# Sorted-token loads ahead of spare pads and weights, scatters without a drain between batches, and output row numbers worked out inside the first routed blocks

## The chip, the cores and the metric

The kernel runs on one core of a Trainium2 chip. The metric is the device time of one launch in microseconds (us). The profile speaks of the engines PE (TensorE), DVE (VectorE), ACT (ScalarE) and POOL (GpSimd), and of SP (SyncE), which here only issues DMAs.

## The reference

One transformer layer over 8 batches of 256 tokens, 512 wide: a cross attention on a context with all but the 54 highest scores masked out, and a mixture of 16 experts, 6 of them for each token, beside a shared expert. Cut to what matters here:

```python
x = x + xattn(layernorm(x), W_qkv, W_o, ..., ctx, ctx, clip_k=54)
h = layernorm(x)
scores = softmax(h @ gate_w.T)
topk_w, topk_ids = top_k(scores, 6)
topk_w = topk_w / (topk_w.sum(-1, keepdims=True) + 1e-20)
combine = einsum('tk,tke->te', topk_w, one_hot(topk_ids, 16))
for e in range(16):                      # lax.scan in the reference
    g, u = split(h @ w13[e].T, 2)        # 352 wide each
    out += combine[:, e:e+1] * ((silu(g) * u) @ w2[e].T)
g, u = split(h @ sw13.T, 2)              # shared expert, 704 wide each
x = x + out + (silu(g) * u) @ sw2.T
```

## The kernel before

Each fp32 matrix product is done as three products of rounded parts (high by high, high by low, low by high). So each operand is split into a high part, which ACT or POOL copies, and a low part, which DVE or POOL subtracts. The high and low parts of weights lie in `slots`, which has room for three sets.

The program has three stages. In the **attention stage** a software pipeline (`iteration(i)` on each engine) takes the 8 batches through attention, the router and, for four batches, the first half of the shared expert. For each batch DVE works out `idx`, the row in the DRAM buffer `sorted_dram` for each of a token's six choices (`positions`), and POOL sends the token rows there with 12 indirect DMAs (`scatter`, L1677: two tiles of 128 tokens, six choices each). Each expert has a region of `sorted_dram`; SP writes a block of zeros behind the last row of each region (L538, the 16 pads), and three more behind the last one (L540, the spare pads), for blocks that belong to no expert.

In the **block stage** TensorE goes through blocks of 128 token rows. A block n is transposed (`block_transpose`, L758), taken through gate and up (`gate_up`, L770), its hidden rows are transposed (`hidden_transpose`, L780) and taken through the down product (`down`, L793). The order on TensorE is a software pipeline, written out by hand: transpose block n+1, transpose the hidden rows of n-1, gate and up of n, down of n-1. Blocks 0 to 7 (`bridge`) are shared-expert blocks on tokens that lie in order. Block 8 is the first routed one: its tokens come from `sorted_dram`, and so its load (`load_sorted`, L553, issued by SP) waits until all scatters and all pads have landed. Sixteen blocks with the second half of the shared expert end the stage. They add to `acc`, where POOL has gathered the routed results (L1796) by `rows_y`.

On DVE each block has `front(n)` (low part of the tokens of n+1, low part of the hidden rows of n-1, both L1162, and the product of silu and up for block n, L1454), then `add_tile` or `take_y` for block n-1, and in routed blocks `keep_weight` (L1473), which copies the block's column of router weights. TensorE's down of block n-1 waits for the low part of the hidden rows of n-1. All of DVE's work is in program order.

`rows_y`, the output row of each choice in `y_dram`, is worked out on DVE in two halves (L1585 to L1592). Each half is four instructions: a comparison over 128x720, a product over 128x720, a sum to 128x48 and an addition. Only the gathers, far later, read the result. In the code before, both halves stand after block 5's front.

Weights: a set of 4352 columns is loaded to `raw` and split into a slot. Set 1 (expert 0) is split in pieces by ACT and DVE (L1488) during blocks 3 to 6. SP loads set 2 (expert 1) to `raw` when the fourth piece is done (L542 and L499). POOL splits this set and all later ones: a copy for the high part (L1752) and a subtraction for the low part (L1754, `raw` minus the high part, both in SBUF), and then loads the next set itself (L1736, L1739). Set 4 goes into the slot of expert 0 and its split waits for TensorE to be done with that expert.

What sets the order is thus each engine's program order with counting semaphores between them; no planner is at work. Before each batch's scatters POOL waits for its indices and, from the second batch on, until all scatters of the batch before have landed (`scattered`).

## Time and profile before

| | |
|---|---|
| time, median of 3 runs | 1222.86 us (1221.92 to 1222.93) |
| time of the profiled execution | 1221.69 us |
| its span, first to last instruction | 1220.1 us |
| mean granted TensorE clock | 0.968 of full speed |
| PE busy | 1135.0 us, 93% |
| DVE busy | 563.3 us, 46% |
| POOL busy | 577.6 us, 47% |
| ACT busy | 324.1 us, 27% |

The profiled execution is within 0.1% of the median, so sums over its trace can be set against the median. Times in the trace count from the first instruction. The attention stage ends at about 300 us, blocks 0 to 7 run until about 380 us, the routed blocks until about 1100 us, the last sixteen to the end. A row of a timeline gives start, duration, engine, line, operation, output and inputs, how many instructions are merged in it, and in brackets how long the engine sat idle before it and what ended that.

### The profile page before, as it was taken

How to read it: one execution, taken by the hardware profiler on the slowest of the kernel's cores; microseconds unless marked ns; L12 is line 12 of the kernel's file. 1: busy time of each engine (PE TensorE's matmuls, PEld its weight loads, DVE VectorE, ACT ScalarE, POOL GpSimd, SP SyncE). 2: the span in 40 equal slices, each digit the busy share in tenths (PEclk: the TensorE clock that was granted, in tenths of full speed). 3: DMA queues.
4: the chain of work that ended last, by engine and by line, in shares of the span. 5: the costliest groups of instructions: out<-in, count | busy, mean ns of one | idle time of the engine just before them, and what ended most of it. 6: DMA issues, size and time to landing. Idle time of an engine off the chain costs nothing.

```text
span 1220.1 us, 24621 instructions
## 1 busy us (share of the span) xinstructions
PE 1135.0 (93%) x6862; PEld 1057.2 (87%) x6863; DVE 563.3 (46%) x1451; ACT 324.1 (27%) x603; POOL 577.6 (47%) x368
## 2 busy tenths in 40 slices
PE   4579989977977999999999999999999999999998
PEld 4579988866867999999999999999999998989997
DVE  5667867865562333333433333343333333333332
ACT  4434544422421222222222222222222222212221
POOL 3542356555656355144225225315588888563500
PEclk9889989978988999999999999999999999999999
DMA  7345468674884443344244243343397796794821
GB/s 294 120 178 209 145 253 311 258 295 172 296 325 161 154 150 119 115 144 158 78 150 146 82 158 125 103 149 116 125 265 201 180 267 148 167 211 100 194 78 51
DMA packets 92077, 212.04 MB, mean 174 GB/s; under 512 B 10512, under 2 KB 10512, under 8 KB 89472
## 3 DMA queue, kind: packets, MB, share of 16 engines
q1 hardware_dynamic: 65008, 127.91, 30.6%
q0 software_dynamic: 27024, 83.57, 24.8%
q8 instruction: 23, 0.38, 0.1%
q14 instruction: 22, 0.18, 0.0%
HBM read 114.30 MB, written 97.15 MB: 173 GB/s over the span
## 4 chain that ended last, share of the span: by engine, by line
PE 69%; POOL 2%; issue 1%; DMA 1%; DVE 0%; SPq 0%; ACT 0%; DVEq 0%
PE ps L770 39%; PE ps L793 21%; PE ps L758 5%; PE ps L780 3%; POOL sorted_dram L1677 2%; DMA sorted_dram<-xn_all,idx 1%; DMA arena<-sorted_dram 0%; DVE acc L1459 0%; DVE tail L1162 0%; ACT tail L944 0%; SPq L545 0%; SPq L553 0%; SPq L564 0%; SPq L565 0%; DVEq L1458 0%
## 5 line engine op out<-in xcount | busy, mean ns | idle before, releaser
L770 PE MATMUL ps<-slots,tail 128*128 (+1 forms) x3168 | 542.0, 326 | 0.0
L770 PEld LDWEIGHTS ps<-slots,tail 128*128 128x128 f32 x3168 | 507.4, 189 | 0.0
L793 PE MATMUL ps<-slots,tail 128*128 (+1 forms) x1188 | 295.1, 393 | 6.0 <-DVE tail L1162 6.0
L793 PEld LDWEIGHTS ps<-slots,tail 128*128 128x128 f32 x1188 | 220.1, 189 | 44.8 <-DVE tail L1162 7.0
L1454 DVE TENSOR_TENSOR arena<-arena,ps 128x352 f32<-128x352 f32 x132 | 68.8, 521 | 339.1 <-ACT arena L1034 339.0
L944 ACT ACTIVATE tail<-ps 128x512 fp32r<-128x512 f32 (+2 forms) x280 | 142.6, 558 | 306.9 <-PE ps L758 282.2
L1752 POOL CAST slots<-raw 128x4352 fp32r<-128x4352 f32 x16 | 62.9, 3932 | 307.4 <-PE ps L793 292.6
L1162 DVE TENSOR_TENSOR tail<-ps,tail 128x512 fp32r<-128x512 f32 (+2 forms) x280 | 167.9, 638 | 53.7 <-ACT tail L944 43.9
L1796 POOL DMA_INDIRECT acc<-y_dram,rows_y x96 | 148.8, 1550 | 68.6 <-DMA y_dram<-arena 37.8
L1034 ACT ACTIVATE arena<-ps 128x352 f32<-128x352 f32 x132 | 61.5, 466 | 419.2 <-PE ps L770 419.1
L1754 POOL TENSOR_TENSOR slots<-raw,slots 128x4352 fp32r<-128x4352 f32 x16 | 153.3, 9583 | 1.4
L1466 DVE TENSOR_SCALAR arena<-ps,weight 128x512 f32<-128x512 f32 x108 | 81.1, 751 | 130.4 <-PE ps L793 130.4
L1677 POOL DMA_INDIRECT sorted_dram<-xn_all,idx x72 | 74.2, 1031 | 44.8 <-issue 23.5
L758 PEld LDWEIGHTS ps<-ident,arena 128*128 128x128 f32 x528 | 64.9, 140 | 34.6 <-DMA arena<-sorted_dram 10.4
L758 PE MATMUL ps<-ident,arena 128*128 128x128 f32 x528 | 80.0, 274 | 15.1 <-DMA arena<-sorted_dram 9.7
L780 PE MATMUL ps<-ident,arena 128*128 128x128 f32 x396 | 65.2, 274 | 1.5 <-DVE arena L1454 1.5
L640 PE MATMUL ps<-slots 128*128 128x256 f32 x384 | 51.9, 296 | 12.3 <-DVE slots L1162 12.3
L640 PEld LDWEIGHTS ps<-slots 128*128 128x128 f32 x384 | 50.3, 204 | 13.7 <-DVE slots L1162 10.4
L678 PE MATMUL ps<-slots,tail 128*128 128x512 f32 x192 | 50.4, 423 | 9.2 <-DVE tail L1162 6.8
L678 PEld LDWEIGHTS ps<-slots,tail 128*128 128x128 f32 x192 | 39.0, 206 | 18.7 <-DVE tail L1162 7.5
L662 PE MATMUL ps<-tail,slots 128*128 128x256 f32 x192 | 34.7, 356 | 16.8 <-DVE tail L1162 16.8
L662 PEld LDWEIGHTS ps<-tail,slots 128*128 128x128 f32 x192 | 33.0, 264 | 19.4 <-DVE tail L1162 19.4
(168 smaller groups left out, 838.7 us busy)
## 6 DMA issues: line engine op xcount, KB each, us to landing
y_dram<-zeros SPq DMA_DIRECT2D x14, 2048.0 KB, 13.3
arena<-sorted_dram SPq DMA_DIRECT2D x108, 264.0 KB, 2.8
y_dram<-arena SPq DMA_DIRECT2D x108, 256.0 KB, 2.0
raw<-w POOLq DMA_DIRECT2D x14, 1408.0 KB
raw<-w POOLq DMA_DIRECT2D x28, 256.0 KB
arena<-xn_dram SPq DMA_DIRECT2D x24, 256.0 KB, 3.4
sorted_dram<-zeros SPq DMA_DIRECT2D x19, 264.0 KB, 3.2
acc<-x SPq DMA_DIRECT2D x8, 512.0 KB, 8.7
```

Of the source, the lines that this page charges most:

```text
L640: mm = pe.matmul(ps_qo[:, j, :], w, a, start=n == 0, stop=n == len(prods) - 1)
L678: mm = pe.matmul(ps_proj[t], o, w, start=n == 0, stop=n == len(prods) - 1)
L758: mm = pe.transpose(ps_bx[:, c, :], xb[j][:, c * P:(c + 1) * P], ident[:, :])
L770: mm = pe.matmul(bank, a[:, c, :], slots[:, bass.ds(off + at, INNER)], start=c == 0 and part == 0 and w == 0, stop=c == KC - 1 and part == 1)
L780: mm = pe.transpose(ps_ht[:, c, :], hid[:, c * P:(c + 1) * P], ident[:, :])
L793: mm = pe.matmul(ps_y[j % 2], a[:, c, :], slots[:, bass.ds(off + at, D)], start=c == 0 and part == 0 and w == 0, stop=c == HC - 1 and part ...
L944: act.activation(dst, src, ACT.Copy).then_inc(done, 1)
L1162: dve.tensor_tensor(dst, src, f32(high), ALU.subtract).then_inc(done, 1)
L1466: dve.tensor_scalar(ys[j % 2], ps_y[j % 2], weight[:, j:j + 1], None, ALU.mult).then_inc(y_taken, 1)
L1677: pool.indirect_dma_start(sorted_dram[:, :], bass.IndirectOffsetOnAxis(idx[:, 2 * b + t, k:k + 1], 0), rows_out[b % XN2S][:, t, :], None). ...
L1754: pool.tensor_tensor(slots[:, at + WSET:at + SLOT], raw[:, :], f32(slots[:, at:at + WSET]), ALU.subtract)\
L1796: pool.indirect_dma_start(acc[:, t, :], None, y_dram[:, :], bass.IndirectOffsetOnAxis(rows_y[:, t, k:k + 1], 0), compute_op=ALU.add)\
```

## The change

Three parts. **SP**: the three spare pads and the load of weight set 2 move behind the first four loads of sorted tokens; the spare pads get a semaphore of their own, `spare_padded`, which is awaited just before the blocks that may be spare. **POOL**: the wait for the scatters of the batch before is taken out. **DVE**: the eight instructions for `rows_y` move from behind block 5 into the first four routed blocks, two behind each `keep_weight`: comparison and product behind blocks 8 and 10, sum and addition behind blocks 9 and 11.

```diff
@@ semaphores @@
         padded = sem("padded")
+        spare_padded = sem("spare_padded")
@@ block.sync @@
             for e in range(EXPERTS):
                 row = sp.value_load(pad_tab[0:1, e:e + 1], min_val=e * REGION, max_val=e * REGION + TOKENS)
                 sp.dma_start(sorted_dram[bass.ds(row, P), :], zeros).then_inc(padded, 16)
-            for m in range(1, UNROLL):
-                sp.dma_start(sorted_dram[bass.ds(row + m * P, P), :], zeros).then_inc(padded, 16)
-            sp.wait_ge(w_ready, 1 + READY)
-            sp.dma_start(raw[:, 0:W13], w13_v[:, 1, :]).then_inc(set2_in, 16)
-            load_down(raw[:, W13:WSET], w2_v, 1, set2_in)
...
             sp.wait_ge(tables_ready, 1)
-            sp.wait_ge(padded, 16 * (EXPERTS + UNROLL - 1))
+            sp.wait_ge(padded, 16 * EXPERTS)
             sp.wait_ge(y_filled, 16 * 2 * FILLS)
             for s in range(XN2S):
                 sp.wait_ge(scattered[s], 16 * TPB * TOPK * len(range(s, BATCH, XN2S)))
@@
                 for j in range(UNROLL):
                     load_sorted(g * UNROLL + j, j, first=True)
 
+            sp.wait_ge(w_ready, 1 + READY)
+            sp.dma_start(raw[:, 0:W13], w13_v[:, 1, :]).then_inc(set2_in, 16)
+            load_down(raw[:, W13:WSET], w2_v, 1, set2_in)
+            for m in range(1, UNROLL):
+                sp.dma_start(sorted_dram[bass.ds(row + m * P, P), :], zeros).then_inc(spare_padded, 16)
+
...
             with sp.Fori(FIRST_ROUTED + 1, FIRST_SPARE) as g:
                 load_and_store(g)
+            sp.wait_ge(spare_padded, 16 * (UNROLL - 1))
             used = load_used(sp)
@@ block.vector @@
             add_tile(4, 0, INSIDE * TPB + 4)
-            half_t = TILES // 2
...
-            for half in range(2):
...
-                step.order()
-                step.did(dve.tensor_tensor(wide, part.unsqueeze(2).broadcast_to(shape),
-                                           blocks_m[:, 1:EXPERTS, 0].unsqueeze(1).broadcast_to(shape), ALU.is_ge))
-                step.order()
-                step.did(dve.tensor_tensor(wide, wide, skipped[:, 0:EXPERTS - 1].unsqueeze(1).broadcast_to(shape), ALU.mult))
-                step.order()
-                step.did(dve.tensor_reduce(shifts[half], wide, AX.X, ALU.add))
-                step.order()
-                dve.tensor_tensor(rows, part, shifts[half], ALU.add).then_inc(rows_y_ready, 1)
             for n in range(6, FIRST):
                 front(n, n % UNROLL)
                 if n == 6:
                     next_lo_piece(3)
                 add_tile(n - 1, n - 1, INSIDE * TPB + n - 1)
...
+            def output_rows(half, part):
...
+                step.order()
+                if part == 0:
+                    step.did(dve.tensor_tensor(wide, chosen_at.unsqueeze(2).broadcast_to(shape),
+                                               blocks_m[:, 1:EXPERTS, 0].unsqueeze(1).broadcast_to(shape), ALU.is_ge))
+                elif part == 1:
+                    step.did(dve.tensor_tensor(wide, wide, skipped[:, 0:EXPERTS - 1].unsqueeze(1).broadcast_to(shape), ALU.mult))
+                elif part == 2:
+                    step.did(dve.tensor_reduce(shifts[half], wide, AX.X, ALU.add))
+                else:
+                    dve.tensor_tensor(rows, chosen_at, shifts[half], ALU.add).then_inc(rows_y_ready, 1)
+
@@ block.vector, first routed group @@
                 keep_weight(n, j)
+                output_rows(j // 2, j % 2 * 2)
+                output_rows(j // 2, j % 2 * 2 + 1)
@@ block.gpsimd, scatter @@
                     pool.wait_ge(idx_ready, b + 1)
-                    if within(b - 1):
-                        pool.wait_ge(scattered[(b - 1) % XN2S], ((b - 1) // XN2S + 1) * (16 * TPB * TOPK))
                     pool.wait_ge(sel_ready, b + 1)
```

How DVE's instructions stand in the program, first before, from the end of block 5's work to block 6's two low parts (`x` is the scratch for the comparison, `tail` takes the low parts):

```order
L1488 TENSOR_TENSOR slots<-raw,slots 128x1088 [waits next_hi]
L1459 TENSOR_TENSOR acc<-ps,acc 128x512 [waits down_mm]
L1585 TENSOR_TENSOR x<-idx,blocks_m 128x720 [waits dve_step]
L1588 TENSOR_TENSOR x<-x,skipped 128x720 [waits dve_step]
L1590 TENSOR_REDUCE x<-x 128x48 [waits dve_step]
L1592 TENSOR_TENSOR rows_y<-idx,x 128x48 [waits dve_step]
L1585 TENSOR_TENSOR x<-idx,blocks_m 128x720 [waits dve_step]
L1588 TENSOR_TENSOR x<-x,skipped 128x720 [waits dve_step]
L1590 TENSOR_REDUCE x<-x 128x48 [waits dve_step]
L1592 TENSOR_TENSOR rows_y<-idx,x 128x48 [waits dve_step]
L1162 TENSOR_TENSOR tail<-ps,tail 128x512 [waits bx_hi]
L1162 TENSOR_TENSOR tail<-ps,tail 128x384 [waits ht_hi]
```

and after the change, from the weight column of block 8 to the end of the first half (lines of the changed kernel; its L1165, L1457, L1469 and L1476 are L1162, L1454, L1466 and L1473 before):

```order
L1476 COPY weight<-arena 128x1
L1595 TENSOR_TENSOR x<-idx,blocks_m 128x720 [waits dve_step]
L1598 TENSOR_TENSOR x<-x,skipped 128x720 [waits dve_step]
L1165 TENSOR_TENSOR tail<-ps,tail 128x512 [waits bx_hi]
L1165 TENSOR_TENSOR tail<-ps,tail 128x384 [waits ht_hi]
L1457 TENSOR_TENSOR arena<-arena,ps 128x352 [waits ht_mm,silu_ready]
L1469 TENSOR_SCALAR arena<-ps,weight 128x512 [waits weight_kept,down_mm]
L1473 TENSOR_LOAD ready_tab
L1473 ISA x2
L1476 ISA [waits y_taken,bx_hi]
L1476 COPY weight<-arena 128x1
L1600 TENSOR_REDUCE x<-x 128x48 [waits dve_step]
```

The eight instructions no longer stand between block 5 and block 6. Two of them now stand between the weight column of block 8 and the low parts that open block 9, and the others likewise behind blocks 9, 10 and 11.

On SP before, from the last pad to the first load of sorted tokens (`w` is a weight array, an ISA row with a wait is the semaphore wait of the DMA behind it):

```order
L538 DMA sorted_dram<-zeros 128x528
L540 ISA
L540 DMA sorted_dram<-zeros 128x528
...
L542 DMA raw<-w 128x2816 [waits w_ready]
L499 DMA raw<-w 128x512 x2
L499 DMA raw<-w 96x512
L565 UNCONDITIONAL_BRANCH [waits scattered0,scattered1,y_filled,scattered2,padded,tables_ready]
L545 TENSOR_LOAD row_tab
L545 ISA x2
L553 ISA [waits bx_mm]
L553 DMA arena<-sorted_dram 128x528
```

and after the change (L539 is the pad, L549 the load of sorted tokens, of which four stand in a row, L569 the spare pad):

```order
L539 DMA sorted_dram<-zeros 128x528
L561 UNCONDITIONAL_BRANCH [waits scattered0,scattered1,y_filled,scattered2,padded,tables_ready]
L541 TENSOR_LOAD row_tab
L541 ISA x2
L549 ISA [waits bx_mm]
L549 DMA arena<-sorted_dram 128x528
...
L566 DMA raw<-w 128x2816 [waits w_ready]
L500 DMA raw<-w 128x512 x2
L500 DMA raw<-w 96x512
L569 ISA
L569 DMA sorted_dram<-zeros 128x528
```

The weight load and the spare pads have moved from ahead of the wait for the scatters to behind the four loads that this wait holds back.

## Rows read from the trace of the kernel before

**Rows 1.** The page, busy time of TensorE: us, share of the span, instructions.
```profile
PE 1135.0 (93%) x6862; PEld 1057.2 (87%) x6863; DVE 563.3 (46%) x1451; ACT 324.1 (27%) x603; POOL 577.6 (47%) x368
```

**Rows 2.** Waits of TensorE in 300 to 480 us: waited for, us in total, times, longest.
```profile
PE ps L758 <- DMA arena<-sorted_dram: 9.7, 1, 9.7
PE ps L793 <- DVE tail L1162: 4.8, 1, 4.8
```

**Rows 3.** Timeline of TensorE: columns as told above.
```profile
358.39 4.21 PE L793 MATMUL ps<-slots,tail 128*128 128x512 f32 x9 [4.79 <-DVE tail L1162]
372.25 1.12 PE L758 MATMUL ps<-ident,arena 128*128 128x128 f32 x4 [9.66 <-DMA arena<-sorted_dram]
...
392.06 2.22 PE L793 MATMUL ps<-slots,tail 128*128 x9
...
405.39 2.21 PE L793 MATMUL ps<-slots,tail 128*128 x9
```

**Rows 4.** The chain that ended last, 361 to 373 us: start, us, what.
```profile
361.09 7.42 DMA sorted_dram<-xn_all,idx
...
369.46 2.75 DMA arena<-sorted_dram
```

**Rows 5.** Timeline of POOL, the scatters of the last two batches.
```profile
323.97 0.95 POOL L1677 DMA_INDIRECT sorted_dram<-xn_all,idx  x1 [3.27 <-DMA sorted_dram<-arena,idx]
...
334.19 1.99 POOL L1677 DMA_INDIRECT sorted_dram<-xn_all,idx  x1 [0.30 <-issue]
...
343.97 0.96 POOL L1677 DMA_INDIRECT sorted_dram<-xn_all,idx  x1 [3.99 <-issue]
...
358.81 1.98 POOL L1677 DMA_INDIRECT sorted_dram<-xn_all,idx  x1 [0.30 <-issue]
```

**Rows 6.** Line 1677 in 315 to 365 us, issue to landing.
```profile
DMA to landing us min/median/max: 2.8/4.4/8.7
```

**Rows 7.** Timeline of SP's DMA issues.
```profile
331.11 19.96 SPq L538 DMA_DIRECT2D sorted_dram<-zeros  x16
...
359.99 0.34 SPq L542 DMA_DIRECT2D raw<-w  x1
```

**Rows 8.** Timeline of DVE: row numbers, then the weight column of block 8.
```profile
350.27 1.44 DVE L1585 TENSOR_TENSOR x<-idx,blocks_m 128x720 f32<-128x720 int32 x1
351.75 0.91 DVE L1588 TENSOR_TENSOR x<-x,skipped 128x720 f32<-128x720 f32 x1
...
388.78 0.16 DVE L1473 COPY weight<-arena 128x1 f32 x1 [0.44 <-ACT tail L944]
388.85 1.15 DVE L1162 TENSOR_TENSOR tail<-ps,tail 128x512 fp32r<-128x512 f32 x2
```

**Rows 9.** Timeline of POOL: splits in the attention stage, then the first weight sets.
```profile
50.82 2.39 POOL L1645 TENSOR_TENSOR slots<-raw,slots 128x1024 fp32r<-128x1024 f32 x1
...
222.14 2.41 POOL L1645 TENSOR_TENSOR slots<-raw,slots 128x1024 fp32r<-128x1024 f32 x1
...
370.15 3.81 POOL L1752 CAST slots<-raw 128x4352 fp32r<-128x4352 f32 x1 [8.10 <-DMA raw<-w]
...
392.85 3.82 POOL L1752 CAST slots<-raw 128x4352 fp32r<-128x4352 f32 x1 [6.66 <-DMA raw<-w]
396.75 9.61 POOL L1754 TENSOR_TENSOR slots<-raw,slots 128x4352 fp32r<-128x4352 f32 x1
...
427.82 3.82 POOL L1752 CAST slots<-raw 128x4352 fp32r<-128x4352 f32 x1 [18.97 <-PE ps L793]
```

**Rows 10.** Timeline of DVE inside those two splits of the attention stage.
```profile
51.60 1.63 DVE L1223 TENSOR_TENSOR thr<-top,negmax 128x2 f32<-128x2 f32 x1
...
222.66 1.98 DVE L1298 TENSOR_TENSOR_SCAN run<-sel 128x32 f32<-128x32 bf16 x1
```

**Rows 11.** Line 1223, all eight: duration in ns, min/median/max.
```profile
L1223 DVE TENSOR_TENSOR thr<-top,negmax x8: 150/153/1632, 51.6 to 282.5; 128x2 f32<-128x2 f32 x8
```

**Rows 12.** Stretch: us, PE busy (instructions), granted TensorE clock, DMA share, GB/s.
```profile
358.40:360.40 2.00, 2.00 (x5) 0.50 0.44 173
```

More of the change, by code:

```diff
@@ L1577, in _ @@
             add_tile(4, 0, INSIDE * TPB + 4)
-            half_t = TILES // 2
-            wide = flat_x2[:, 0:half_t * TOPK * (EXPERTS - 1)].rearrange("p (r e) -> p r e", e=EXPERTS - 1)
-            shape = [P, half_t * TOPK, EXPERTS - 1]
-            for half in range(2):
-                part = idx[:, half * half_t:(half + 1) * half_t, :].rearrange("p t k -> p (t k)")
-                rows = rows_y[:, half * half_t:(half + 1) * half_t, :].rearrange("p t k -> p (t k)")
-                step.order()
-                step.did(dve.tensor_tensor(wide, part.unsqueeze(2).broadcast_to(shape),
-                                           blocks_m[:, 1:EXPERTS, 0].unsqueeze(1).broadcast_to(shape), ALU.is_ge))
-                step.order()
-                step.did(dve.tensor_tensor(wide, wide, skipped[:, 0:EXPERTS - 1].unsqueeze(1).broadcast_to(shape), ALU.mult))
-                step.order()
-                step.did(dve.tensor_reduce(shifts[half], wide, AX.X, ALU.add))
-                step.order()
-                dve.tensor_tensor(rows, part, shifts[half], ALU.add).then_inc(rows_y_ready, 1)
             for n in range(6, FIRST):
@@ L1597, in _ @@
                 add_tile(n - 1, n - 1, INSIDE * TPB + n - 1)
+            half_t = TILES // 2
+            wide = flat_x2[:, 0:half_t * TOPK * (EXPERTS - 1)].rearrange("p (r e) -> p r e", e=EXPERTS - 1)
+            shape = [P, half_t * TOPK, EXPERTS - 1]
+            def output_rows(half, part):
+                chosen_at = idx[:, half * half_t:(half + 1) * half_t, :].rearrange("p t k -> p (t k)")
+                rows = rows_y[:, half * half_t:(half + 1) * half_t, :].rearrange("p t k -> p (t k)")
+                step.order()
[8 more added lines that the diff above has]
+                    dve.tensor_tensor(rows, chosen_at, shifts[half], ALU.add).then_inc(rows_y_ready, 1)
             first = FIRST_ROUTED
```

## The prediction

> **What bounds the kernel now.** I read the page's busy times first: TensorE is busy for 93% of the span [rows 1], so only its gaps and the stretches at the low clock can be won. Then the waits of TensorE around the first routed block: only two are worth naming, 9.7 us for the load of sorted tokens and 4.8 us for a low part from DVE [rows 2]. The timeline puts the shorter one ahead of block 5's down, which starts at 358.39, and the longer one ahead of block 8's transpose at 372.25 [rows 3]. The shorter one is DVE's eight row-number instructions, which start at 350.27 [rows 8]. The chain of waits names what stood behind the longer: the last scatter, issued at 361.09, took 7.42 us to land; SP then needed 0.95 us to issue the load at 369.46, and it landed 2.75 us later [rows 4]. So the 4.8 us are hidden by the longer wait behind them: without them TensorE would be at block 8 by about 356 and wait for the same load. What sets the start of the routed blocks is the last scatter. From there on TensorE runs with a period of 6.66 us for a block (half of 392.06 to 405.39 [rows 3]), and all that is late on DVE in a block delays it.
>
> **The scatters.** POOL's two last batches start at 323.97 after 3.27 us of waiting for the batch before, and there is a hole of 3.99 us ahead of the row at 343.97 [rows 5]. Between other issues the hole is 0.30 us. The second hole gives 3.7 us. Of the first I take 2.5, since DVE has the indices only about then. Five of the 24 issues are long, 1.99 us at 334.19 the first and 1.98 us at 358.81 the last, against 0.96 us [rows 5]. Two of the five lie over the row-number comparison, which goes away from there (about 0.8 us each), and the last lies over the fourth weight piece of DVE, which will come after the last scatter (1.0 us); one more weight piece, which fell into the hole, will now meet a scatter (0.9 us lost). Sum: 2.5 + 3.7 + 1.6 + 1.0 - 0.9 = 7.9 us, so the last scatter is issued at 353.2.
>
> It took 7.42 us to land because SP's weight load went out at 359.99 [rows 7] and shared the DMA engines with it. The median of the scatters here is 4.4 us, between 2.8 and 8.7 [rows 6]. I take 4.4 us, since the pads, whose 16 issues go out from 331.11 over 19.96 us [rows 7], are over by then: landed at 357.6. With the 0.95 and 2.75 us from above, block 8 starts at 361.3 instead of 372.25: 10.9 us gained. With 2.8 or 8.7 us to land it would be 12.5 or 6.6 us.
>
> The three spare pads and the weight load cost SP nothing where they now stand: block 12's load waits for DVE anyway. But the weight load is now issued after four sorted loads. At 1.25 us for an issue with its table look-up (19.96 over 16 [rows 7]) that is 358.55 + 3.75 + 0.6 = 362.9. Before, the load was issued at 359.99 and POOL began the split at 370.15 [rows 7, 9], 10.2 us; without scatters in between I take 9: the split of set 2 begins at 371.9, where the bounds are 370 and 374. So POOL's split is later by 1.8 us while the blocks are earlier by 10.9.
>
> **The row numbers in their new place.** By their durations alone they nearly fit. A comparison and a product are 1.44 + 0.91 us [rows 8]. In block 8 they start when the weight column is done, 388.9 in the old time. The two low parts behind them (1.15 us) then end at 392.4 instead of 390.0, and TensorE wants them for block 8's down at 392.06 [rows 3, 8]: 0.4 us lost, and again in block 10. The sums and additions behind blocks 9 and 11 fit.
>
> What decides is what POOL does meanwhile. It splits weights, and its subtraction reads two operands from SBUF. DVE's comparison (`idx`, `blocks_m`), product and addition read two from SBUF as well; in the routed blocks before, every DVE instruction of size reads one of its inputs from PSUM. Rows with two SBUF inputs on DVE inside such a POOL subtraction are few, but they are plain: at 51.60 an addition over 128x2 took 1.63 us and ended at 53.23, and POOL's subtraction ran from 50.82 to 53.21; at 222.66 a scan over 32 took 1.98 us and ended at 224.64, POOL's ran from 222.14 to 224.55 [rows 9, 10]. The first has a median of 153 ns over its eight instances [rows 11]. So DVE stands still until POOL's instruction is over. Those POOL instructions took 2.4 us; the ones of a weight set take 9.61 us, behind a copy of 3.8 us [rows 9].
>
> In the new times: the copy of set 2 runs 371.9 to 375.7, the subtraction 375.8 to 385.4. Block 8's comparison wants to start at 388.9 - 10.9 = 378.0, in the middle of it. It starts at 385.4, comparison, product and low parts end at 385.4 + 1.44 + 0.04 + 0.91 + 1.15 = 389.0, and block 8's down, due at 392.06 - 10.9 = 381.2, is 7.8 us late. After a wait of 4.79 us the same nine matmuls took 4.21 us at a granted clock of 0.50, the lower level of 1.2 GHz, against 2.22 us [rows 3, 12]; so 2.0 us more.
>
> The next split starts 22.7 us after the first (392.85 less 370.15 [rows 9]), at 394.6, with its subtraction from 398.5 to 408.1. Block 9's addition comes at about 395.4, inside the copy, and waits some 3 us, of which 2.2 reach TensorE. Block 10's comparison would start at 388.9 + 13.3 - 10.9 + 9.8 + 2.2 = 403.3, again inside the subtraction. So block 10's down starts at 408.1 + 1.44 + 0.04 + 0.91 + 1.15 + 0.05 = 411.7, where it was at 405.39 before [rows 3]: 6.3 us late, and 2.0 us for the clock again. This no longer depends on the first stop: as long as block 10's comparison comes before 408.1, the end of POOL's second subtraction sets the time, and that hangs on SP's weight load. Block 11's addition is free, since POOL's next split waits for expert 0 to end, at 427.82 before [rows 9]. From here on all is shifted: blocks, stores, gathers and the tail wait for one another as before.
>
> **Sum.** 6.3 + 2.0 = 8.3 us slower: 1221.69 + 8.3 = 1230.0 against the profiled execution, which lies 1.2 us under the median; against the median 1231.2. Its own range is 1228 to 1234.5: the weight load's landing (370 to 374) and the scatter's (2.8 to 8.7 us) move it one for one, and the clock costs 1 to 3 us.
>
> The rows show DVE held for the rest of a POOL instruction of 2.4 us, not of one of 9.6 us. The Trainium skill says in "SBUF — State Buffer", section "Who interferes with whom", that a DVE instruction with two SBUF inputs contends with a GpSimd instruction that reads SBUF, and that the one issued second is blocked until the whole first instruction is over. By that rule the sum is the one above; if the port were given back after some 2 us, the longest hold that the rows show, it would be the second rival below.
>
> **Rivals.**
> First, DVE isn't held at all here, because the wide comparison is not the kind of instruction that was held (the held ones are tiny). For it: no row has such a wide one beside a POOL subtraction. Then the gain stands, 10.9 less 2 x 0.4 us: 1212.8. Chance 0.08.
>
> Second, the hold is bounded or met only once. Held for 2 us, block 8's low parts end at 383.6 instead of 381.2, 2.4 us late and 2.0 us for the clock, twice: -10.9 + 8.8 = -2.1 us, 1220.8. If only the first subtraction is met in full: 389.0 - 392.06 + 2.0 + 0.4 = -0.7 us, 1222.2. If only the second is met, the result is the forecast's. Against it: block 8's comparison lies 2.2 us behind the start of the first subtraction and 7.4 ahead of its end. Chance 0.08.
>
> Third, on the slower side still: the scatters land no earlier, since without pauses they and the pads crowd the DMA engines, or POOL's second subtraction gets in ahead of block 9's waiting addition. The first puts the weight load some 5 us later and with it all behind: +13 us. In the second the addition waits until 408.1, and block 9's down starts at 409.5 against 398.7: 10.8 + 2.0 + 0.4 = +13.2 us. Both 1236. It decides if the addition reaches DVE after 398.4. Chance 0.12.
>
> **How the numbers follow.** The forecast has 0.72. A change under 0.2% (2.4 us) can't be told from none. Faster: the first rival and over half of the second, 0.13. The same: the rest of it, 0.03. Slower: 0.84. The range for 8 times in 10 takes the forecast's own and the third rival: 1226 to 1237.
>
> **What would show it.** Right: last scatter issued near 353 and landed near 358; block 8's transpose near 361; the comparison of block 8 takes 7 to 9 us instead of 1.44 and ends just after POOL's subtraction; the same near 408; two new waits of TensorE's down for DVE's low part, 7.8 and about 6 us, with a granted clock of 0.50 behind each; the rest of the routed blocks as before, at 6.66 us. Wrong: a comparison of 1.4 us beside a running subtraction, or a weight set that lands so late that the comparison is through before the subtraction starts.

## The result, and the profile after

The changed kernel takes 1227.53 us in the median of 4 runs (1226.65 to 1229.28), beside 1222.39 us (1221.05 to 1222.93, 4 runs) for the kernel before on the same chip. The ratio is 1.005, with a 95% interval of 1.0035 to 1.0065: slower by 5.1 us. The forecast was 1231.2 us in a range of 1226 to 1237, so the sign and the range held, and the size was 3.7 us too large. The profiled execution has a span of 1226.0 us, 5.9 us more than the one of before. One of the eight runs of the kernel before that stand beside the first four experiments fell in a slow state (1625.59 us) and counts in no ratio; without it the median given there, 1220.16 us, would be 1220.12.

The page of the changed kernel, busy times (engine, us, share of the span, instructions):

```profile
PE 1137.5 (93%) x6862; PEld 1058.6 (86%) x6863; DVE 579.6 (47%) x1451; ACT 324.2 (26%) x603; POOL 573.7 (47%) x368
```

Against [rows 1] DVE has 16.3 us more for the same 1451 instructions, so some now take longer. The waits of TensorE in 300 to 480 us (waited for, us in total, times, longest) say what that does:

```profile
PE ps L796 <- DVE tail L1165: 14.8, 3, 8.5
PE ps L761 <- DMA arena<-sorted_dram: 5.8, 1, 5.8
```

In [rows 2] there were 9.7 us for the sorted load and 4.8 us for a low part from DVE. The first has become 5.8 us, and in place of one wait for DVE there are three. TensorE's timeline (start, duration, engine, line, operation, and in brackets the idle time ahead and what ended it) answers to [rows 3]:

```profile
359.40 1.11 PE L761 MATMUL ps<-ident,arena 128*128 128x128 f32 x4 [5.84 <-DMA arena<-sorted_dram]
...
388.68 3.93 PE L796 MATMUL ps<-slots,tail 128*128 x9 [8.51 <-DVE tail L1165]
...
399.13 2.31 PE L796 MATMUL ps<-slots,tail 128*128 x9 [1.91 <-DVE tail L1165]
...
410.84 4.20 PE L796 MATMUL ps<-slots,tail 128*128 x9 [4.37 <-DVE tail L1165]
414.84 1.06 PE L761 MATMUL ps<-ident,arena 128*128 128x128 f32 x4
```

Block 8 starts at 359.40 instead of 372.25, 12.9 us earlier. Then the downs of blocks 8, 9 and 10 wait, and block 10's down starts at 410.84 instead of 405.39, 5.5 us later than before. DVE's timeline names the instructions that are late:

```profile
376.80 9.73 DVE L1595 TENSOR_TENSOR x<-idx,blocks_m 128x720 f32<-128x720 int32 x1
386.57 0.91 DVE L1598 TENSOR_TENSOR x<-x,skipped 128x720 f32<-128x720 f32 x1
387.39 1.15 DVE L1165 TENSOR_TENSOR tail<-ps,tail 128x512 fp32r<-128x512 f32 x2
...
394.49 3.44 DVE L1602 TENSOR_TENSOR rows_y<-idx,x 128x48 int32<-128x48 int32 x1
...
402.38 6.32 DVE L1595 TENSOR_TENSOR x<-idx,blocks_m 128x720 f32<-128x720 int32 x1
...
416.90 0.21 DVE L1602 TENSOR_TENSOR rows_y<-idx,x 128x48 int32<-128x48 int32 x1
```

and POOL's what ran beside them:

```profile
371.95 3.82 POOL L1758 CAST slots<-raw 128x4352 fp32r<-128x4352 f32 x1 [20.92 <-DMA raw<-w]
375.86 9.44 POOL L1760 TENSOR_TENSOR slots<-raw,slots 128x4352 fp32r<-128x4352 f32 x1
...
394.05 3.82 POOL L1758 CAST slots<-raw 128x4352 fp32r<-128x4352 f32 x1 [6.18 <-issue]
397.95 9.52 POOL L1760 TENSOR_TENSOR slots<-raw,slots 128x4352 fp32r<-128x4352 f32 x1
```

The reader is to put ends beside each other. The first comparison took 9.73 us where [rows 8] had 1.44: it ends at 386.53, 1.23 us after POOL's subtraction ended at 385.30. The first addition took 3.44 us and ends at 397.93, just behind the end of POOL's copy at 397.87; the last one meets nothing and takes 0.21 us. The second comparison took 6.32 us and ends at 408.70, again 1.23 us behind POOL's subtraction. Over their usual times the three took 8.3, 3.2 and 4.9 us, 16.4 in sum, which is what DVE's busy time has grown by.

The start of the routed blocks now hangs on something else than before. In the chain of waits (start, us, what):

```profile
351.85 4.05 DMA sorted_dram<-zeros
...
356.75 2.60 DMA arena<-sorted_dram
```

In [rows 4] a scatter stood in the first of these places. Now it is the last of the 16 pads, because the last scatter is issued before it, at 350.07:

```profile
350.07 0.96 POOL L1683 DMA_INDIRECT sorted_dram<-xn_all,idx  x1 [0.30 <-issue]
```

### The profile page after: what moved, and what is told of

Same layout as the page of the kernel before. It is cut to its first block, busy times and chain, and to the rows that moved or that the text cites. A ratio compares the mean times of both kernels' runs of the same rounds, so it can differ in the third digit from the quotient of the medians.

```text
span 1226.0 us, 24614 instructions
## 1 busy us (share of the span) xinstructions
PE 1137.5 (93%) x6862; PEld 1058.6 (86%) x6863; DVE 579.6 (47%) x1451; ACT 324.2 (26%) x603; POOL 573.7 (47%) x368
## 4 chain that ended last, share of the span: by engine, by line
PE 75%; DVE 4%; issue 2%; SPq 2%; DMA 1%; ACT 1%; DVEq 0%; ACTq 0%
PE ps L773 39%; PE ps L796 22%; PE ps L761 5%; PE ps L783 3%; PE ps L681 2%; DVE x L1595 1%; PE ps L665 1%; SPq L538 1%; DVE tail L1165 1%; PE ps L720 1%; PE ps L704 0%; SPq L539 0%; PE ps L643 0%; PE ps L613 0%; DMA sorted_dram<-zeros 0%
## 5 line engine op out<-in xcount | busy, mean ns | idle before, releaser
L796 PEld LDWEIGHTS ps<-slots,tail 128*128 128x128 f32 x1188 | 221.2, 190 | 55.8 <-issue 15.6
L1457 DVE TENSOR_TENSOR arena<-arena,ps 128x352 f32<-128x352 f32 x132 | 68.8, 521 | 332.0 <-ACT arena L1037 332.0
L1165 DVE TENSOR_TENSOR tail<-ps,tail 128x512 fp32r<-128x512 f32 (+2 forms) x280 | 168.0, 639 | 47.0 <-ACT tail L947 38.6
L1469 DVE TENSOR_SCALAR arena<-ps,weight 128x512 f32<-128x512 f32 x108 | 81.1, 751 | 137.0 <-PE ps L796 137.0
L1683 POOL DMA_INDIRECT sorted_dram<-xn_all,idx x72 | 70.6, 980 | 38.2 <-issue 20.4
L665 PE MATMUL ps<-tail,slots 128*128 128x256 f32 x192 | 34.4, 354 | 16.8 <-DVE tail L1165 16.8
```

The costliest lines, as they stand in the source:

```text
L665: mm = pe.matmul(ps_qo[:, j, :], v, a, start=n == 0, stop=n == len(prods) - 1)
L796: mm = pe.matmul(ps_y[j % 2], a[:, c, :], slots[:, bass.ds(off + at, D)], start=c == 0 and part == 0 and w == 0, stop=c == HC - 1 and part ...
L1165: dve.tensor_tensor(dst, src, f32(high), ALU.subtract).then_inc(done, 1)
L1469: dve.tensor_scalar(ys[j % 2], ps_y[j % 2], weight[:, j:j + 1], None, ALU.mult).then_inc(y_taken, 1)
```

## The experiments

Each is given with its ratio to the kernel before and that ratio's 95% interval. "Shift" is the start of a block's transpose in its trace, less the one in the trace of before.

**The rows of `rows_y` alone, and all but them.** Theory: the row numbers in the routed blocks cost what the earlier loads win, and more. Rival: the scatters and loads themselves bring nothing, or the new place costs only its durations. First, the changed kernel with the row numbers back behind block 5:

```diff
-                output_rows(j // 2, j % 2 * 2)
-                output_rows(j // 2, j % 2 * 2 + 1)
...
+            for half in range(2):
...
+                dve.tensor_tensor(rows, part, shifts[half], ALU.add).then_inc(rows_y_ready, 1)
```

> The changed kernel with the eight row-number instructions back behind block 5's front; loads and scatters as changed. Held-port theory (DVE instructions with two SBUF inputs stand still while POOL splits a weight set): all the loss sits in the moved row numbers, so this keeps the gain: block 8's transpose near 362.5 (block 5's down ends there again), no new wait of a down on DVE in blocks 8 to 11, 1210 to 1213 us. Rival, that the later weight load or the missing drains cost the time: still near 1227 us. Rival, that the loads bring nothing: near 1222 us.

Measured: 1205.84 us (1205.44 to 1208.18), 0.9885 (0.9867 to 0.9902), while the kernel before had 1220.16. The wait of TensorE in 300 to 480 us that is left is the one at the old place:

```profile
PE ps L796 <- DVE tail L1165: 4.8, 1, 4.8
```

The wait for the sorted load is gone. The other two parts of the change are worth 14 us, and block 8 starts at 360.54. The time and the start of block 8 are both better than expected (1210 to 1213 us, and near 362.5). Of the 15.6 us between the two spans, 1220.1 less 1204.5, 1.8 lie ahead of block 7 and 2.1 behind block 86, where single profiles of one kernel differ as much (below), and 1.7 are block 8 itself, which takes 6.80 us instead of 8.54. The other 9.9 us are what had been expected of the earlier loads and scatters. Second, the kernel before with only the row numbers moved (the last part of the change's diff, nothing else):

> The kernel before with only the row numbers moved into blocks 8 to 11. Held-port theory: slower than before, 1226 to 1233 us; here the weights land earlier against the blocks, so the hold should fall on other instructions than in the changed kernel: the comparison behind block 8 comes after POOL's first subtraction and is free, and the addition behind block 9 (0.2 us of work) falls into the second and takes up to 9 us. Rival, that only DVE's own extra work counts: two times 0.4 us, within 1 us of before.

Measured: 1230.07 us (1228.91 to 1232.57), 1.0081 (1.0062 to 1.0101). The timeline of DVE and POOL:

```profile
389.03 1.45 DVE L1592 TENSOR_TENSOR x<-idx,blocks_m 128x720 f32<-128x720 int32 x1
...
395.95 9.43 POOL L1759 TENSOR_TENSOR slots<-raw,slots 128x4352 fp32r<-128x4352 f32 x1
...
396.81 8.63 DVE L1599 TENSOR_TENSOR rows_y<-idx,x 128x48 int32<-128x48 int32 x1
```

Here the first comparison falls between two of POOL's splits and takes 1.45 us. It is the small addition, 0.21 us long by itself, that meets the subtraction and takes 8.63 us. So it is not the width of the comparison that counts, but what POOL is doing when an instruction of this kind is issued. The new place costs 11.4 us from block 13 on in this pair of traces, and 9.9 us by the medians, with nothing won ahead of it.

**The same instructions at the same place, with one operand in PSUM.** Theory: DVE is held because both its inputs are in SBUF. Rival: it is held by any POOL subtraction, or POOL's work slows all of DVE. `bounds` and `skips` are copied to a free PSUM bank once:

```diff
+            in_psum = ps[:, 2, :]
+            bounds, skips = in_psum[:, 0:EXPERTS - 1], in_psum[:, EXPERTS:2 * EXPERTS - 1]
+            shift_of = in_psum[:, 64:64 + half_t * TOPK]
...
+            step.did(dve.tensor_copy(bounds, blocks_m[:, 1:EXPERTS, 0]))
+            step.did(dve.tensor_copy(skips, skipped[:, 0:EXPERTS - 1]))
...
-                                               blocks_m[:, 1:EXPERTS, 0].unsqueeze(1).broadcast_to(shape), ALU.is_ge))
+                                               bounds.unsqueeze(1).broadcast_to(shape), ALU.is_ge))
```

> The changed kernel; the bounds, the skipped rows and the shifts, one operand of each two-operand row-number instruction, are kept in a free PSUM bank, so that none of them reads two operands from SBUF. Same work in the same place. Held-port theory: the comparison behind block 8 takes 1.4 to 1.6 us beside POOL's running subtraction, no wait of a down over 1 us, 1211 to 1214 us. Rival, that the width or the place of the work is what costs: stays near 1227 us.

Measured: 1209.92 us (1206.18 to 1210.84), 0.9903 (0.9881 to 0.9925). The timeline of POOL and DVE, with POOL's subtraction and DVE's first comparison:

```profile
378.44 9.57 POOL L1766 TENSOR_TENSOR slots<-raw,slots 128x4352 fp32r<-128x4352 f32 x1
...
380.13 0.89 DVE L1601 TENSOR_TENSOR x<-idx,ps 128x720 f32<-128x720 int32 x1
...
387.43 0.20 DVE L1608 TENSOR_TENSOR rows_y<-idx,ps 128x48 int32<-128x48 int32 x1
```

The comparison starts 1.7 us behind the start of POOL's subtraction, wholly inside it, and takes 0.89 us; the addition of block 9 lies inside it too and takes 0.20 us. TensorE waits for no low part from DVE any more in 300 to 480 us. The place in the program is the one of the changed kernel; the home of one operand makes 16.8 us by the spans, 1226.0 less 1209.2, and 19.0 us between blocks 7 and 14, since block 7 came 3.7 us later in this execution. Both forms of the rival fall.

**The row numbers in the gap ahead of block 8.** Theory: any place where POOL runs no subtraction will do, and TensorE waits for the sorted load there anyway. The eight instructions stand ahead of block 7's front:

```diff
             for n in range(6, FIRST):
+                if n == 7:
...
+                        step.did(dve.tensor_tensor(wide, part.unsqueeze(2).broadcast_to(shape),
+                                                   blocks_m[:, 1:EXPERTS, 0].unsqueeze(1).broadcast_to(shape), ALU.is_ge))
...
                 front(n, n % UNROLL)
```

> The changed kernel with all eight row-number instructions ahead of block 7's front on DVE, where DVE sat idle for 6.24 us waiting for block 8's tokens and POOL runs no split. Held-port theory: the eight take 6.9 us at their usual durations, TensorE's start of block 8 stays near 359.4 to 361, no stop in blocks 8 to 11, 1210 to 1213 us, faster than both kernels. Rival, that DVE becomes late for block 7: 1 to 2 us more.

Measured: 1210.59 us (1206.53 to 1214.14, 5 runs), 0.9912 (0.9884 to 0.9941). The instructions take their usual times:

```profile
355.19 1.35 DVE L1590 TENSOR_TENSOR x<-idx,blocks_m 128x720 f32<-128x720 int32 x1
```

and TensorE's longest wait in 300 to 480 us is again for the load, with none for a low part:

```profile
PE ps L761 <- DMA arena<-sorted_dram: 6.0, 1, 6.0
```

This has no wait for a low part from DVE at all, and yet its span is 1209.0 us where the kernel with the row numbers behind block 5, which waits 4.8 us for DVE, has 1204.5. The intervals of the two ratios overlap, so the medians don't decide it; the traces say what lies behind it. 2.9 us of the 4.5 fall behind block 86, a stretch in which single profiles differ that much (below). The other 1.7 us arise at block 8: here its transpose starts at 359.92 and block 9's 9.06 us later; there it starts at 360.54 and block 9's comes 6.80 us later, close to the 6.66 us of the blocks that follow. The two transposes with the row numbers in the gap:

```profile
359.92 1.12 PE L761 MATMUL ps<-ident,arena 128*128 128x128 f32 x4 [6.03 <-DMA arena<-sorted_dram]
...
368.98 0.63 PE L761 MATMUL ps<-ident,arena 128*128 128x128 f32 x4 [0.17 <-issue]
```

and behind block 5:

```profile
356.53 4.21 PE L796 MATMUL ps<-slots,tail 128*128 128x512 f32 x9 [4.77 <-DVE tail L1165]
360.54 0.74 PE L761 MATMUL ps<-ident,arena 128*128 128x128 f32 x4
...
367.34 0.60 PE L761 MATMUL ps<-ident,arena 128*128 128x128 f32 x4
```

TensorE's granted clock in the kernel with the row numbers behind block 5 (stretch; us and for each engine busy us and instructions; clock, DMA share, GB/s):

```profile
358.00:360.00 2.00, 2.00 (x6) 1.61 (x5) 0.11 (x1) 0.00 (x0) 0.00 (x0) 0.50 0.62 172
360.00:362.00 2.00, 2.00 (x13) 1.70 (x13) 0.75 (x2) 0.69 (x2) 0.00 (x0) 0.80 0.78 245
362.00:364.00 2.00, 2.00 (x14) 2.00 (x13) 1.10 (x2) 0.29 (x1) 0.00 (x0) 1.00 0.93 291
```

and in the one with the row numbers in the gap:

```profile
360.00:362.00 2.00, 2.00 (x9) 2.00 (x10) 1.93 (x4) 0.89 (x2) 0.00 (x0) 0.50 0.86 252
362.00:364.00 2.00, 2.00 (x8) 2.00 (x8) 1.13 (x3) 0.20 (x1) 0.00 (x0) 0.50 0.96 325
```

In the first, TensorE idles ahead of block 5's down, and the lower level of 1.2 GHz falls on that down, which stands in time that would have been waited for the load anyway; with block 8 the clock is back. In the second it idles just ahead of block 8, and the lower level falls on block 8 itself. So in this pair of traces TensorE's 4.8 us at the old place put block 8 0.6 us later and saved 2.3 us on it: 1.7 us won.

**The two halves of the earlier start.** The kernel before without POOL's wait for the scatters of the batch before:

```diff
-                    if within(b - 1):
-                        pool.wait_ge(scattered[(b - 1) % XN2S], ((b - 1) // XN2S + 1) * (16 * TPB * TOPK))
```

> The kernel before with only the wait between scatter batches taken out. The last scatter should be issued 6 us earlier (near 355), but SP still issues the weight load ahead of the sorted loads, once DVE's fourth weight piece is done at about 360, and the first sorted load queues behind its 2.1 MB. Theory that the parts need each other: block 8 starts 2 to 4 us earlier than before, 1217 to 1221 us. Rival, that the drains were the whole wait: 6 us or more earlier, under 1216 us.

Measured: 1214.79 us (1213.49 to 1215.35), 0.9948 (0.9928 to 0.9968), before 1220.93. That is more than was expected, and as a time it is the rival's (under 1216 us). But block 8 starts at 367.05, 5.2 us earlier than before: more than the 2 to 4 us of the theory, less than the 6 us of the rival, and what holds it is the theory's sorted load, shown below. And the kernel before with only SP's order changed (the SP part of the diff):

> The kernel before with only SP's order changed: sorted loads ahead of the weight load and the spare pads. The last scatter is issued near 361 as before, but lands in 3 to 4.5 us instead of 7.42, since no weight load shares the DMA engines: block 8 starts 3 to 4 us earlier, 1217 to 1220 us. Rival, that the scatters' landing has nothing to do with the weight load: block 8 starts at 372, 1222 us, or later.

Measured: 1216.79 us (1214.97 to 1222.90, 10 runs), 0.9973 (0.9958 to 0.9988). In its chain of waits:

```profile
362.74 2.73 DMA sorted_dram<-xn_all,idx
...
366.41 2.55 DMA arena<-sorted_dram
```

The last scatter is issued 1.6 us later than in [rows 4], and takes 2.73 us to land instead of 7.42. What is gone from beside it is the weight load, so that did hold it. The spare pads moved too, but they were not beside it, since in the kernel before their issues were over by 353.57:

```profile
351.27 2.30 SPq L540 DMA_DIRECT2D sorted_dram<-zeros  x3
```

How much the weight load costs a scatter is told only roughly by one pair. In five profiles with that load ahead of the last scatter (the kernel before twice, the one with only the row numbers moved, the two with the 128x1 addition) it landed in 6.36 to 8.58 us; in four without (this one, the compact operand, the best place with PSUM operands, the row numbers in the gap) in 2.73 to 5.73 us.

By their medians the two halves are worth 6.1 and 4.1 us, and both together 14.3 us (the first experiment). What is missing from the sum is seen in the chain of waits of the kernel with only the scatters changed:

```profile
361.21 5.79 DMA arena<-sorted_dram
367.05 1.11 PE ps L758 x4
```

There the weight load, issued at 358.30, doesn't meet the last scatter but the sorted load itself, which takes 5.79 us instead of the 2.75 of [rows 4]: 3.0 us that only both edits together win. With 1.7 us for the clock from the experiment ahead and the two shifts of 5.1 and 3.5 us at block 14, that makes 13.3 us, and the first experiment's shift there is 13.5. The agreement is partly luck: against the second profile of before, whose block 14 lies at 415.88 (below), the same sum is 16.9 us and the shift 15.2. By the medians 4.1 us are missing from the sum of the halves, and the two terms for it make 4.7.

**One small instruction.** Theory: a DVE instruction with both inputs in SBUF is held until POOL's is over, however small. Rival: what counts is the elements it moves. Into the kernel before goes one addition over 128x1, whose output nothing reads, between block 7's two low parts, once with both inputs in SBUF (below) and once with `ps[:, 2, 0:1]` for `skipped[:, 0:1]`, which lies in PSUM:

```diff
                 if not last:
                     tokens_lo(n + 1, j + 1)
+                if tiny is not None:
+                    step.order()
+                    step.did(dve.tensor_tensor(tiny_out[:, :], zeros[:, 0:1], tiny, ALU.add))
...
-                front(n, n % UNROLL)
+                front(n, n % UNROLL, tiny=skipped[:, 0:1] if n == 7 else None)
```

> The kernel before with one more DVE instruction, an addition over 128x1 with both inputs in SBUF, between the two low parts that open block 7, where POOL's first weight subtraction runs (374.05 to 383.6). Held-port theory: it takes some 9 us instead of 0.15, ends with POOL's instruction, and block 6's down, due at 378.7, starts near 384.3: with the clock's 2 us 7 to 8 us slower. Rival, that only wide instructions or much DVE work cost: no change.

> The same added instruction in the same place with its second input read from PSUM. Held-port theory: about 0.15 us, no change from before within 0.2%. Rival, that any added instruction there costs the 7 us: as slow as the run with both inputs in SBUF.

Measured with both in SBUF: 1226.92 us (1226.46 to 1229.75), 1.0058 (1.0035 to 1.0081). With one in PSUM: 1220.95 us (1219.77 to 1223.49, 10 runs), 1.0004 (0.9993 to 1.0015). The timeline of POOL and DVE, first with both in SBUF:

```profile
375.31 9.45 POOL L1758 TENSOR_TENSOR slots<-raw,slots 128x4352 fp32r<-128x4352 f32 x1
...
376.46 8.32 DVE L1485 TENSOR_TENSOR tiny_out<-zeros,skipped 128x1 f32<-128x1 f32 x1
```

then with one in PSUM:

```profile
373.95 9.53 POOL L1758 TENSOR_TENSOR slots<-raw,slots 128x4352 fp32r<-128x4352 f32 x1
...
375.78 0.15 DVE L1485 TENSOR_TENSOR tiny_out<-zeros,ps 128x1 f32<-128x1 f32 x1
```

One element for each partition cost the kernel 6.0 us, where 7 to 8 had been expected. It ended at 384.78, POOL's subtraction at 384.76. That is about what the whole change cost.

**The best place with the best operands.** The changed kernel with the row numbers behind block 5 and one operand in PSUM (the first and the third experiment together):

> The changed kernel with the eight row-number instructions back at their old place behind block 5 (as in e1), and one operand of each comparison, product and addition in PSUM (as in e3). My theory: two things are left at the old place, a wait of TensorE's down for DVE's low part of 4.8 us, which opens ahead of block 5's down, and POOL's scatters beside DVE's instructions with two SBUF inputs. With PSUM operands a comparison takes 0.89 us instead of 1.4 (two of them: 1.1 us less), against some 0.4 us for two copies of the bounds: the wait shrinks from 4.8 to about 4.1 us. If the block stage's start hangs on the last scatter, this gives nothing there, and if it hangs on the wait alone it gives 0.7 us: 1205 to 1206, the same as e1 within its interval. Rival, that the two-SBUF instructions cost POOL's scatters time and this sets block 8: no scatter issue above 1.2 us over the row numbers, block 8 earlier by 1 to 2 us, 1203 to 1204.

Measured: 1206.61 us (1205.54 to 1207.91), 0.9886 (0.9857 to 0.9916), before 1219.92. The wait for DVE shrank as expected,

```profile
PE ps L796 <- DVE tail L1165: 4.0, 1, 4.0
PE ps L761 <- DMA arena<-sorted_dram: 0.5, 1, 0.5
```

but the load is now waited for instead, and block 8 comes 13.53 us behind block 7, where it came 13.55 us behind in the first experiment. The rival was right in its step and not in its sum: the long scatter issue beside the row numbers, 1.66 us at 349.06 in the first experiment, is gone (none above 1.12 us behind 342), but what set block 8 there was the wait for DVE and not the scatters. The two kernels can't be told apart, and either beats the kernel before and the changed one by over 13 us.

**A compact operand in SBUF.** The copy of the bounds to PSUM changed two things: their memory, and that the 15 bounds, read from `blocks_m` at every 16th element, became compact. To part the two, the kernel of the first experiment with a compact copy in SBUF:

```diff
+            step.did(dve.tensor_copy(bounds[:, 1:EXPERTS], blocks_m[:, 1:EXPERTS, 0]))
...
-                                           blocks_m[:, 1:EXPERTS, 0].unsqueeze(1).broadcast_to(shape), ALU.is_ge))
+                                           bounds[:, 1:EXPERTS].unsqueeze(1).broadcast_to(shape), ALU.is_ge))
```

> The changed kernel with the row numbers behind block 5 (as in e1), and the 15 bounds of the comparison copied once to a compact SBUF tile; in e1 they are read from blocks_m with a stride of 16 elements. With one operand in PSUM the comparison took 0.89 us instead of 1.35 to 1.45, but the copy to PSUM had also made the bounds compact. Theory one, it is the stride: the comparison takes 0.88 to 0.95 us here too, both operands in SBUF, and the time is that of e9, 1204 to 1208 us. Theory two, it is PSUM: it stays at 1.35 to 1.45 us. Either way the product stays at 0.91 us.

Measured: 1205.82 us, one run, before 1219.48 us. The timeline of DVE and POOL:

```profile
347.10 0.91 DVE L1591 TENSOR_TENSOR x<-idx,bounds 128x720 f32<-128x720 int32 x1
347.40 1.45 POOL L1681 DMA_INDIRECT sorted_dram<-xn_all,idx  x1 [0.31 <-issue]
348.05 0.91 DVE L1594 TENSOR_TENSOR x<-x,skipped 128x720 f32<-128x720 f32 x1
...
350.05 0.90 DVE L1591 TENSOR_TENSOR x<-idx,bounds 128x720 f32<-128x720 int32 x1
```

Theory one holds: 0.91 us with both operands in SBUF. The stride made the comparison slow, and the PSUM operand only kept it from being held. (POOL's issue of a scatter beside it took 1.45 us instead of 0.96.) This rests on one run, in which no subtraction of POOL ran beside the comparison. That a compact operand alone doesn't keep an instruction from being held is seen in the additions, whose two inputs are compact in SBUF: they were held for 3.2 and 8.4 us.

**Both kernels once more.** To tell how far single profiles differ:

> The kernel before, unchanged, profiled once more: how far one execution's stages differ from another's. In the changed kernel's trace the routed blocks from 13 to 86 lie 8.0 us behind those of before, and the last ones 6.0 us. Theory one: the 2 us are how the single profile of before fell in the stretch of the gathers (8 of 9 other profiles are some 2 us shorter there). Then this profile, too, is 1.5 to 3 us shorter between block 86 and block 131 than the first one of before, and the attention stage may differ by up to 2 us. Theory two: the changed kernel wins 2 us there by what it does. Then this profile agrees with the first within 0.7 us in that stretch.

> The changed kernel, unchanged, profiled once more. My theory: the two held comparisons repeat to within 0.5 us of their place against POOL's subtraction (both end just after it, 7 to 10 us and 4 to 7 us long), since the place of POOL's split follows SP's weight load and DVE's follows block 8. The shift between blocks 7 and 13 is 9.5 to 10.5 us again. Rival, that the hold depends on how the load of sorted tokens and the weights fall: one of the two comparisons is much shorter, and the shift differs by over 2 us.

Measured: 1221.47 us and 1227.11 us, one run each. The stretches of the block stage, by the starts of the transposes (the last column the time from block 131 to the end):

```
us from block to block        7 to 14    14 to 86   86 to 131   end
before (first profile)         65.27      479.52     306.25     20.2
before, once more              69.48      479.52     304.23     20.2
with the 128x1, one in PSUM    69.17      479.52     304.64     20.2
after (first profile)          75.35      479.52     304.26     20.1
after, once more               74.74      479.53     304.20     20.2
```

Theory one holds: the late stretch is 2.0 us shorter in the second profile of the unchanged kernel too. All that the change does lies between blocks 7 and 14. And the first profile of before was lucky there, by 4 us against the other two: in the second one the last scatter was issued 2.6 us later, at 363.73, behind a hole of 5.52 us. It was unlucky by 2.3 us ahead of it (block 7 at 348.83 instead of 346.40 and 346.57) and by 2.0 us behind block 86. The held instructions repeat: 8.92, 3.64 and 6.31 us in the second profile of after, where the first had 9.73, 3.44 and 6.32. From block 7 to block 13 the second profile of after is 9.1 us longer than the first of before, where 9.5 to 10.5 had been expected.

## Why the prediction was right, and where its size was off

**What bounds the kernel.** Right: the last scatter set the start, and the 4.8 us were hidden behind the wait for it. With the row numbers put back the 4.8 us stay and the 9.7 are gone.

**The scatters.** The last one was issued at 350.07, forecast 353.2. The first of the 24 went out at 320.25 instead of the 323.97 of [rows 5]:

```profile
320.25 0.96 POOL L1683 DMA_INDIRECT sorted_dram<-xn_all,idx  x1 [0.30 <-issue]
```

That is 3.7 us where 2.5 had been taken. The pause of 3.27 us went wholly, and 0.7 us are the attention stage, since the batch ahead of these two began at 304.99 instead of 305.73. The second pause gave 3.7 us, as forecast. The largest part of the miss is the long issues: they lost 3.6 us where 1.7 had been taken, and none of these 24 was above 1.36 us. About 0.8 us of this is luck, for the issue that took 1.99 us at 334.19 before took 1.22 us here, and 2.00 us in the second profile of after. Landing was 4.4 us in the median, as taken from [rows 6].

**"The pads are over by then"**: this step failed. SP's 16 issues took 22.87 us instead of the 19.96 of [rows 7], and the last pad, issued at 351.85, landed at 355.90 and opened the load. It moved nothing in the sum: block 8 still came at 359.40 instead of the 361.3 forecast, and what followed was held by DVE all the same.

**SP's weight load and POOL's split.** Two misses that cancelled. The load was issued at 361.01 (forecast 362.9), and POOL began 10.9 us later instead of 9, at 371.95 (forecast 371.9).

**The first hold.** Right. Forecast: wanted at 378.0, held to the end of the subtraction at 385.4, low parts ready at 389.0, down 7.8 us late. Measured: issued by 376.80, subtraction over at 385.30, down at 388.68 after 8.51 us of waiting. The Trainium skill says in "SBUF — State Buffer", section "Who interferes with whom", that of two such instructions the one issued second is blocked until the whole first is over; by that rule the sum came out, and the traces agree with it: instructions that took 9.73, 8.63, 8.32 and 6.32 us ended 0.02 to 1.23 us behind the end of POOL's subtraction. The first rival (no hold, 1212.8 us) is close to what the kernel with PSUM operands gave, 1209.9 us: about that is what the change would have given without the hold.

**Block 9's addition.** Right: at 394.49 instead of 395.4, held for the copy and not for the subtraction, 1.91 us of waiting on TensorE against 2.2. That it was through by 397.93 and POOL's subtraction began at 397.95 is what kept the third rival (1236 us) away. The kernel with only the row numbers moved shows it: there the addition came at 396.81, after the subtraction had begun, and took 8.63 us.

**The second hold.** Right in kind, 0.9 us early: 408.70 for the comparison's end against 409.5, block 10's down at 410.84 against 411.7. The clock cost more than the 2.0 us charged: 1.99 us on the down (4.20 us against the 2.21 of [rows 3]) and more behind it, since it was not back when the down ended:

```profile
412.90:414.90 2.00, 2.00 (x7) 1.41 (x6) 0.00 (x0) 0.00 (x0) 0.00 (x0) 0.50 0.88 356
```

This is the stretch ahead of the transpose at 414.84, which took 1.06 us; a row of four without a wait took 0.60 before. From block 14 on all is 7.99 us late, where the forecast had 8.3.

**"From here on all is shifted"**: this is the step that missed the size. The shift was to stay 8.3 us to the end. It stayed 7.99 us through block 86, and was 6.0 us at block 131. The changed kernel didn't win these 2 us: the kernel before does the same in its second profile. The forecast took the one profile of before for the kernel, and set the new times against its block 14 at 414.10, where the other two profiles of the same work have 415.88 and 415.74. Against those the routed blocks are 5.7 to 6.4 us late, and the median's 5.1 us is near. Block 8's start before hung on when the last scatter of one execution went out, which differed by 2.6 us between its two profiles; after the change block 14 hangs on SP's weight load and two of POOL's subtractions, and differs by 0.5 us between two profiles.

The last part is the offset of 1.2 us between the profile and the median of before, which the forecast added: the profiled execution of after lies on its median (1227.63 and 1227.53). The 3.7 us are 0.3 at block 14, 2.0 behind block 86, 1.2 of offset, and rounding.

## What to carry to other kernels

Ahead of moving a DVE instruction, read where its inputs live and what POOL does at the new place: with both inputs in SBUF, beside a POOL copy or subtraction that reads SBUF, its price is not its duration but all that is left of POOL's instruction; with one input in PSUM it was not held. A shift that is read off two single profiles carries the luck of both; profile each twice, and compare stretch by stretch, before a few us are given a cause. And where TensorE must idle, an earlier wait inside the same stretch can cost next to nothing (0.6 us for 4.8 here), and can even take the low clock off the work that follows.

## What the runs showed of the hardware

The hold has nothing to do with the size of the held instruction: a 128x1 addition took 8.32 us beside POOL's subtraction, and 0.15 us with one input in PSUM. A copy on POOL, with one input in SBUF, holds as well (3.44 us for an addition of 0.21).

It goes the other way, too. POOL's indirect DMA issues, 0.96 us each, went up where one met DVE's comparison and product with both inputs in SBUF: to 1.67 and 1.86 us in the kernel before, to 1.65 and 1.66 us in the ones with only the scatters changed and with the row numbers put back, to 1.45 us with the compact operand. Where that DVE work stood elsewhere or had one input in PSUM (the changed kernel in both profiles, the one with the row numbers in the gap, and the best place with PSUM operands) none of the issues behind 342 was above 1.12 us. This is read from traces, not from an experiment of its own.

The comparison over 128x720 takes 1.35 to 1.45 us when its second operand is read at every 16th element, and 0.91 us when that is compact, in SBUF as in PSUM. That had not been expected; the price in the trace was taken for the price of the operation.
